# Layer 1's attention: the output weight's low part moved from GpSimd to VectorE, and the group weights in four raw slots

**Profiler page.** How to read it: one execution, slowest core, us unless ns; L and a number is a source line. 1 busy time by engine, 2 the same in 40 slices (tenths; PEclk the granted TensorE clock), 3 DMA queues, 4 the chain that set the end, 5 groups by cost and what they waited for, 6 DMA issues and landing times.

```text
span 417.3 us, 6678 instructions; the slowest of 8 cores (412.6 to 417.3 us)
## 1 busy us (share of the span) xinstructions
PE 339.2 (81%) x2274; PEld 295.8 (71%) x2274; DVE 310.3 (74%) x754; ACT 249.2 (60%) x475; POOL 170.9 (41%) x205
## 2 busy tenths in 40 slices
PE   0846795996998998987699996889999999862597
PEld 0724684986997897887599995567787778641375
DVE  2589999588788968663678967977889888714862
ACT  1332566765677777765368854666778676532363
POOL 2398687256536422002000002246566665613125
PEclk9975898899899999999599999699999999877589
DMA  7810201200004001002144544114442241305200
GB/s 202 268 45 1 102 2 50 102 0 2 2 0 152 1 2 52 0 2 101 20 166 132 214 146 165 29 71 153 152 150 76 91 167 62 119 1 197 102 2 6
DMA packets 8865, 34.50 MB, mean 83 GB/s; under 512 B 1472, under 2 KB 2048, under 8 KB 7424
## 3 DMA queue, kind: packets, MB, share of 16 engines
q1 hardware_dynamic: 8832, 34.08, 24.1%
HBM read 33.95 MB, written 0.07 MB: 81 GB/s over the span
## 4 chain that ended last, share of the span: by engine, by line
PE 48%; DVE 24%; issue 12%; POOL 5%; ACT 4%; DMA 4%; SPq 2%; DVEq 0%; POOLq 0%; ACTq 0%
PE PS L184 11%; PE PS L185 10%; PE PS L186 10%; PE PS L551 3%; PE PS L669 3%; PE PS L681 3%; DVE PT_lo L1301 2%; DVE KN L1278 2%; POOL rr L1816 2%; DMA mu<-in_mask_up 2%; DMA W_raw<-in_w_groups 2%; DVE MX L1377 2%; DVE KN L1288 2%; DVE KN L1277 1%; SPq L387 1%
## 5 line engine op out<-in xcount | busy, mean ns | idle before, releaser
L908 ACT ACTIVATE prob<-PS,NM,RQ 128x640 f32<-128x640 f32 (+1 forms) x32 | 30.0, 937 | 11.2 <-DVE NM L1380 11.0
L894 ACT ACTIVATE prob<-prob,RC 128x640 f32<-128x640 f32 (+1 forms) x32 | 28.2, 882 | 12.9 <-DVE RC L1296 12.8
L1816 POOL TENSOR_TENSOR rr<-vv,vec 128x2 f32<-128x2 f32 (+1 forms) x44 | 33.8, 769 | 3.4
L1558 DVE TENSOR_SCALAR KN<-KN,mv,rr 128x128 f32<-128x128 f32 (+1 forms) x64 | 31.8, 546 | 3.1 <-POOL rr L1816 3.0
L1301 DVE TENSOR_TENSOR PT_lo<-PS,PT_hi 128x640 fp32r<-128x640 f32 (+1 forms) x32 | 28.4, 887 | 7.2 <-ACT PT_hi L888 7.1
L1377 DVE TENSOR_REDUCE MX<-PS 128x1 f32<-128x640 f32 (+1 forms) x32 | 28.2, 882 | 4.9 <-PE PS L542 4.8
L551 PE MATMUL PS<-ident,prob 128*128 128x128 f32 x176 | 26.0, 285 | 7.0 <-DVE PT_lo L1301 7.0
L184 PE MATMUL PS<-W_hi,ctx_hi 128*128 128x256 f32 x96 | 29.5, 307 | 2.1 <-DVE ctx_lo L1333 1.2
L184 PE MATMUL PS<-PT_hi,V_hi 128*128 128x256 f32 x96 | 29.7, 309 | 1.4 <-DVE PT_lo L1301 1.3
L1799 POOL TENSOR_SCALAR ln_v<-mv 128x2 f32<-128x2 f32 (+1 forms) x4 | 0.8, 190 | 71.2 <-DVE mv L1187 71.2
L184 PE MATMUL PS<-W_hi,QT_hi 128*128 128x256 f32 (+2 forms) x96 | 29.1, 303 | 0.3 <-DVE QT_lo L1765 0.3
(11 more groups left out here) (270 smaller groups left out, 1222.4 us busy)
## 6 DMA issues: line engine op xcount, KB each, us to landing
W_raw<-in_w_experts SPq DMA_DIRECT2D x8, 1024.0 KB, 5.7
W_raw<-in_w_groups SPq DMA_DIRECT2D x14, 512.0 KB, 6.4
W_raw<-in_w_groups SPq DMA_DIRECT2D x8, 768.0 KB, 5.5
W_raw<-in_w_groups SPq DMA_DIRECT2D x3, 1024.0 KB, 6.0
W_raw<-in_w_experts SPq DMA_DIRECT2D x5, 608.0 KB, 5.3
W_raw<-in_w_groups SPq DMA_DIRECT2D x8, 256.0 KB, 5.6
XS<-in_w_experts SPq DMA_DIRECT2D x2, 608.0 KB, 4.0
V<-in_w_experts SPq DMA_DIRECT2D x1, 608.0 KB, 4.9
```

Of the source, the lines that this page charges most:

```text
L894: nc.scalar.activation(p, p, ACT.Copy, scale=RC[:, u % 4, 0:1]).then_inc(L0["pnorm"], 1)
L908: nc.scalar.activation(probs[t][:, 0:w], PS[:, base:base + w], ACT.Exp, bias=NM[:, u % 4, 0:1], scale=RQ[:, col:col + 1], accum_out=SM[:, ...
L1558: last = nc.vector.tensor_scalar(kn[:, m, :], raw[:, m, :], mv[0:rows_, n % 2, m, 0:1], rr[0:rows_, n % 2, m:m + 1], ALU.subtract, ALU.mult)
L1816: nc.gpsimd.tensor_tensor(root, vv[0:rows_, n % 2, 0:blocks], minus_half[0:rows_, :].broadcast_to([rows_, blocks]), ALU.pow).then_inc(L["r ...
```

**Timings so far.**

| what | value |
| --- | --- |
| median of 3 runs | 418.68 us (417.98 to 427.79) |
| the profiled execution | 419.47 us, its span 417.3 us (8 cores: 412.6 to 417.3) |
| busy, share of the span | PE 339.2 us (81%), VectorE 310.3 (74%), ScalarE 249.2 (60%), GpSimd 170.9 (41%) |
| chain that ended last | PE 48%, VectorE 24%, issue 12%, GpSimd 5%, ScalarE 4%, DMA 4% |
| layer 1's attention in the trace | from about 253 us to 380 us |
| projections of a group's queries (L669) on the chain start at | 262.83, 277.07, then 302.48, 315.34, 328.22, 341.07 us |
| VectorE in one slot, 302.48 to 315.34 us | idle before its instructions 0.7 + 0.4 + 0.3 + 0.2 + 0.1 us |
| ScalarE's waits for the output weight (L982 behind a DMA), 260 to 380 us | 7.7 us in 5, longest 3.2 |

**Reference program.**

```python
def _L1_xattn_ref(...):                       # 16 heads, 8 groups of 2 heads, head size 128
    ln_out = _ln(hidden_states, ln_w, ln_b)
    q = _ln(_fp8_linear_pertensor(ln_out, wq, wq_scale, q_in_scale).reshape(b, s, g, hpg, d), qln_w, qln_b)
    k = _ln(_fp8_linear_pertensor(ln_out, wk, wk_scale, k_in_scale).reshape(b, s, g, d), kln_w, kln_b)
    v = _fp8_linear_pertensor(ln_out, wv, wv_scale, v_in_scale).reshape(b, s, g, d)
    core = _gqa(q, k, v).reshape(b, s, nh * d)
    qx = _ln(_fp8_linear_pertensor(ln_out, wqx, wqx_scale, qx_in_scale).reshape(b, s, g, hpg, d), qxln_w, qxln_b)
    kx, vx = jnp.split(jnp.einsum('bsi,oi->bso', cond, w_kv_x), 2, axis=-1)
    xout = _gqa(qx, _ln(kx.reshape(b, sc, g, d), kxln_w, kxln_b), vx.reshape(b, sc, g, d)).reshape(b, s, nh * d)
    catq = _div_clamp_fp8(jnp.concatenate([core, xout], axis=-1), proj_smooth)
    return jnp.einsum('bsi,oi->bso', catq, wproj) * (proj_in_scale * proj_w_scale)

x = x + _L0_xattn_ref(_layernorm(x), ctx_2048, ...)
x = x + _L0_ffn_ref(_layernorm(x), ...)       # 8 experts
x = x + _L1_xattn_ref(_layernorm(x), ctx_2048, ...)
x = x + _L1_ffn_ref(_layernorm(x), ...)       # 8 groups of experts
```

**Patch.**

`wo_lo1` goes from GpSimd's program to VectorE's, between the clipping of the group before and the maximum of the scores (`max1`). A new tensor `G_raw`, in the place of layer 0's attention tensors, has two more raw slots for a group's weights, so that groups rotate over four. Groups 0 and 1 are loaded between layer 0's experts, groups 2 and 3 when the last of these experts is split, and each later group when the group four before it is used up. Layer 1's eight experts get a slot each, in these same four slots. Every use of a raw slot goes through `group_raw(i, a, z)`, and the semaphores of the three parts are four instead of two.

```diff
@@ -57,9 +57,7 @@
 FW = G_DN + 2 * H
 NE1 = G1 * GS
-F_SLOTS = 6
-F_AFTER = (("proj", 4 * GROUPS1 - 4), ("proj", 4 * GROUPS1), ("proj", 4 * GROUPS1), ("outt", GROUPS1),
-           ("wo_lo", GROUPS1 - 1), ("wo_lo", GROUPS1))
+F_AFTER = tuple(after for g in range(GROUPS1 - 4, GROUPS1) for after in (("proj", 4 * g + 4), ("wo_lo", g + 1)))
 V_KNORM, V_QLN, V_QXLN, V_KLN, V_KXLN = 0, 1, 3, 5, 7
@@ -257,6 +255,7 @@
             PT = Split(sb0("PT_hi", [P, 2, KEY_TILES, T], F32R), sb0("PT_lo", [P, 2, KEY_TILES, T], F32R))
             OT = Split(sb0("OT_hi", [P, 2, 4, T], F32R), sb0("OT_lo", [P, 2, 4, T], F32R))
         K1, Q1 = sb("K1", [P, 2, KEYS]), sb("Q1", [P, 2, T])
+        G_raw = sb("G_raw", [P, 2 * GW])
         PS = stack.enter_context(nc.psum_tensor("PS", [P, 8 * BANK], F32))
@@ -285,9 +284,7 @@
         UP1, DN1 = HC * 2 * I1, 2 * H
-        expert1_slots = (W_raw[:, GW:GW + FW], XS[:, 0:FW], W_raw[:, 0:FW],
-                         V1[:, :, :, :].rearrange("p g k d -> p (g k d)")[:, KEYS + H:KEYS + H + FW],
-                         W_raw[:, GW + FW:GW + 2 * FW], W_raw[:, FW:2 * FW])
+        expert1_slots = tuple(raw[:, at:at + FW] for raw in (G_raw, W_raw) for at in (0, FW, GW, GW + FW))
         def bank(n, width=BANK, rows=P, at=0):
             return PS[0:rows, n * BANK + at:n * BANK + at + width]
...
@@ -353,9 +350,10 @@
             return ((0, 3072), (1024, 2048))[e % 2]
-        def group_raw(i):
-
-            return (i + 1) % 2 * GW
+        def group_raw(i, a, z):
+
+            at = i % 2 * GW
+            return (G_raw, W_raw)[i // 2 % 2][:, at + a:at + z]
         def out_split(i):
@@ -370,7 +368,7 @@
         def expert1(e, a, z):
-            return expert1_slots[e % F_SLOTS][:, a:z]
+            return expert1_slots[e][:, a:z]
         @blk.sync
@@ -399,60 +397,54 @@
                     sp.dma_start(W_raw[:, O0:GW], wg_d[g, :, O0:GW]).then_inc(L0["wo_in"], 16)
             sp.wait_ge(L0["wo_lo"], GROUPS0)
             sp.dma_start(W_raw[:, expert_raw(2):expert_raw(2) + EW], we_d[2]).then_inc(e_in[2], 16)
-            for e in range(3, E0):
+            def load_expert(e):
                 sp.wait_ge(M0["up_lo"], e - 2)
                 sp.wait_ge(M0["dn_lo"], e - 2)
                 sp.dma_start(W_raw[:, expert_raw(e):expert_raw(e) + EW], we_d[e]).then_inc(e_in[e % 3], 16)
+
             def load_context(i):
-                a = group_raw(i)
-                if i >= 2:
-                    sp.wait_ge(L1["c_lo"], i - 1)
-                sp.dma_start(W_raw[:, a:a + KV0], wg_d[GROUPS0 + i, :, 0:KV0]).then_inc(c_in[i % 2], 16)
+                if i >= 4:
+                    sp.wait_ge(L1["c_lo"], i - 3)
+                sp.dma_start(group_raw(i, 0, KV0), wg_d[GROUPS0 + i, :, 0:KV0]).then_inc(c_in[i % 4], 16)
             def load_projections(i):
-                a = group_raw(i)
-                if i >= 2:
-                    sp.wait_ge(L1["proj"], 4 * (i - 2) + 4)
-                sp.dma_start(W_raw[:, a + KV0:a + O0], wg_d[GROUPS0 + i, :, KV0:O0]).then_inc(g_in[i % 2], 16)
+                if i >= 4:
+                    sp.wait_ge(L1["proj"], 4 * (i - 4) + 4)
+                sp.dma_start(group_raw(i, KV0, O0), wg_d[GROUPS0 + i, :, KV0:O0]).then_inc(g_in[i % 4], 16)
             def load_output(i):
-                a = group_raw(i)
-                if i >= 2:
-                    sp.wait_ge(L1["wo_lo"], i - 1)
-                sp.dma_start(W_raw[:, a + O0:a + GW], wg_d[GROUPS0 + i, :, O0:GW]).then_inc(go_in[i % 2], 16)
-
-            def wait_split0(e):
-                sp.wait_ge(M0["up_lo"], e + 1)
-                sp.wait_ge(M0["dn_lo"], e + 1)
-
-
-            wait_split0(E0 - 3)
-            load_context(0)
-            wait_split0(E0 - 2)
-            load_projections(0)
-            load_output(0)
-            wait_split0(E0 - 1)
-            load_context(1)
-            load_projections(1)
-            load_output(1)
+                if i >= 4:
+                    sp.wait_ge(L1["wo_lo"], i - 3)
+                sp.dma_start(group_raw(i, O0, GW), wg_d[GROUPS0 + i, :, O0:GW]).then_inc(go_in[i % 4], 16)
+
+            def load_group(i):
+                load_context(i)
+                load_projections(i)
+                load_output(i)
+
+            load_expert(3)
+            load_expert(4)
+            sp.wait_ge(L0["y"], GROUPS0)
+            load_group(0)
+            load_expert(5)
+            load_expert(6)
+            load_group(1)
+            load_expert(7)
+
+            sp.wait_ge(M0["up_lo"], E0)
+            sp.wait_ge(M0["dn_lo"], E0)
+            load_group(2)
+            load_group(3)
             sp.wait_ge(M0["x_done"], E0)
             for t in range(TT):
                 sp.dma_start(XO[t * OT_ROWS:(t + 1) * OT_ROWS, :], X[0:OT_ROWS, t, :]).then_inc(own_copied, 16)
-            for i in range(2, GROUPS1 + 1):
-                if i < GROUPS1:
-                    load_context(i)
-                    load_projections(i)
-                if i >= 3:
-                    load_output(i - 1)
+            for i in range(4, GROUPS1):
+                load_group(i)
             for e in range(G1):
-                if e < F_SLOTS:
-                    used, count = F_AFTER[e]
-                    sp.wait_ge(L1[used], count)
-                else:
-                    sp.wait_ge(M1["up_lo"], e - F_SLOTS + 1)
-                    sp.wait_ge(M1["dn_lo"], e - F_SLOTS + 1)
+                used, count = F_AFTER[e]
+                sp.wait_ge(L1[used], count)
                 if e >= 4:
                     sp.wait_ge(f_in[e % 4], 16)
                 sp.dma_start(expert1(e, 0, FW), wf_d[e]).then_inc(f_in[e % 4], 16)
...
@@ -978,9 +970,9 @@
                     act.wait_ge(M0["y"], E0)
                 elif i >= 3:
                     act.wait_ge(L1["y"], i - 2)
-                act.wait_ge(go_in[i % 2], 16 * (i // 2 + 1))
+                act.wait_ge(go_in[i % 4], 16 * (i // 4 + 1))
                 nc.scalar.activation(W.hi[:, out_split(i):out_split(i) + 4 * H],
-                                     W_raw[:, group_raw(i) + O0:group_raw(i) + GW], ACT.Copy).then_inc(L1["wo_hi"], 1)
+                                     group_raw(i, O0, GW), ACT.Copy).then_inc(L1["wo_hi"], 1)
             for e in range(E0):
                 if e == E0 - 1:
@@ -1508,9 +1500,9 @@
                     nc.vector.tensor_tensor(a.lo, h, f32(a.hi), ALU.subtract).then_inc(M0["a_lo"], 1)
             def c_lo(i):
-                at, raw = i % 2 * 512, group_raw(i)
+                at = i % 2 * 512
                 dve.wait_ge(L1["c_hi"], i + 1)
-                nc.vector.tensor_tensor(W.lo[:, at:at + 512], W_raw[:, raw:raw + 512], f32(W.hi[:, at:at + 512]),
+                nc.vector.tensor_tensor(W.lo[:, at:at + 512], group_raw(i, 0, 512), f32(W.hi[:, at:at + 512]),
                                         ALU.subtract).then_inc(L1["c_lo"], 1)
             for e in range(E0):
@@ -1528,6 +1520,12 @@
             c_lo(0)
             add_expert0(E0 - 1)
+
+            def wo_lo1(i):
+                at = out_split(i)
+                dve.wait_ge(L1["wo_hi"], i + 1)
+                nc.vector.tensor_tensor(W.lo[:, at:at + 4 * H], group_raw(i, O0, GW), f32(W.hi[:, at:at + 4 * H]),
+                                        ALU.subtract).then_inc(L1["wo_lo"], 1)
             def front1(i, k):
                 n = 4 * i + k
@@ -1664,6 +1662,7 @@
                 if i == -1:
                     quantise_in()
                 if now:
+                    wo_lo1(i)
                     max1(i)
                 if old:
                     power_out1(i - 1)
@@ -1888,12 +1887,6 @@
             norm_rows(norms[1])
-            def wo_lo1(i):
-                at, raw = out_split(i), group_raw(i) + O0
-                pool.wait_ge(L1["wo_hi"], i + 1)
-                nc.gpsimd.tensor_tensor(W.lo[:, at:at + 4 * H], W_raw[:, raw:raw + 4 * H], f32(W.hi[:, at:at + 4 * H]),
-                                        ALU.subtract).then_inc(L1["wo_lo"], 1)
-
             def rstd1(i, k):
                 n = 4 * i + k
                 rows_, blocks = (OWN, 4) if k == 2 else (P, 2)
@@ -1920,8 +1913,6 @@
                 new, now, old = i + 1 < GROUPS1, 0 <= i < GROUPS1, 0 <= i - 1
                 if new and i >= 0:
                     rstd1(i + 1, 0)
-                if now:
-                    wo_lo1(i)
                 if old:
                     quantise_out1(i - 1)
                 if new and i >= 0:
```

More of the change, by code:

```diff
@@ L319, in build @@
         e_in = [sem(f"expert_in{i}") for i in range(3)]
-        c_in = [sem(f"group_context_in{i}") for i in range(2)]
-        g_in = [sem(f"group_in{i}") for i in range(2)]
-        go_in = [sem(f"group_out_in{i}") for i in range(2)]
+        c_in = [sem(f"group_context_in{i}") for i in range(4)]
+        g_in = [sem(f"group_in{i}") for i in range(4)]
+        go_in = [sem(f"group_out_in{i}") for i in range(4)]
         f_in = [sem(f"expert1_in{i}") for i in range(4)]
@@ L646, in project1 @@
```

(16 more changed lines are left out.)

**Predicted.** Layer 1's attention was taken as bound by a chain of waits, 12.85 us per group, with VectorE's stalled normalisation standing out. From 418.7 us, 9 us for the groups and 1 us for transfers gave 408.7 us, range 402 to 414 us.

**After the run.** Run time went down by 0.9%.

The kernel after takes 414.65 us (median of 4 runs, 414.46 to 414.92), the kernel before 418.46 us (median of 4, 417.98 to 427.79). The ratio is 0.991, with a 95% interval of 0.9885 to 0.9934. It is faster, by 0.9%, and its time lies above the range of the prediction. Some executions of a kernel are disturbed (the 427.79 us is one); the ratios, and the times given for the experiments, leave them out, the two medians above do not.

The account below looks back on a forecast made before the run.

Parts of the forecast that it names:

- The stall: Layer 1's attention: GpSimd's output-weight subtraction stretches VectorE's pair of normalisations from 0.60 to 2.45 us, and TensorE stands still behind VectorE.
- a gain of 1.1 us net in each group, 9 us in all: Layer 1's attention, 8 key-value groups: time won by taking the output weight's subtraction off GpSimd, after VectorE's cost for it.
- 1.85 us of stall: Layer 1's attention, per group: VectorE gets back 2.45 - 0.60 us on its normalisations once GpSimd's subtraction is gone.
- 0.75 us of new work that would reach the chain: VectorE, ahead of the maximum: of an estimated 1.3 us for the subtraction, a little over half reaches the chain.
- all of the new work on the chain: Layer 1's attention: if the subtraction's whole 1.3 us falls on the chain, only 4.4 + 1 us are won, 413 us.
- VectorE as full: Layer 1's attention: VectorE, by the profile's table, is nearly full in each slot; a reason given for the 0.75 us.
- The transfers, 1 us: First groups of layer 1: earlier loads into four raw slots take away ScalarE's short waits for output weights, 1 us.
- The way to a slower kernel: Layer 0's experts: groups 0 and 1 queue ahead of experts 5 and 7, 8.5 us each; without slack 17 us, about 426 us.

**Why the prediction was wrong.**

The prediction was 408.7 us, with a range of 402 to 414 us; the kernel took 414.65 us, where it took 418.46 us before.

**The stall was seen rightly, what lay behind it was not.** The prediction said that GpSimd's subtraction of the output weight's low part stops VectorE's normalisations, and TensorE behind them. For VectorE that held: the pair of normalisations went from 2.45 us to 0.60 us. With only the subtraction moved to VectorE, and all transfers as before, the kernel took 0.9885 of the time before (0.9856 to 0.9914), and the whole change 0.991 (0.9885 to 0.9934); the two cannot be told apart. With only the four raw slots it took 1.0029 (1.0002 to 1.0055).

**The step that failed: a gain of 1.1 us net in each group, 9 us in all.** This was 1.85 us of stall less 0.75 us of new work that would reach the chain. Both terms miss. The new work on VectorE cost nothing in the slot: with the subtraction cut from 1024 columns to 4, the slot stayed at 12.40 us, and VectorE waited 1.49 us for TensorE's scores instead of 0.43 us. The worse miss is the 1.85 us, which was taken one for one as time of the slot: even with all of the new work on the chain the prediction had 413 us, less than was measured. While VectorE stood still, TensorE did not stand still behind it; it went on with context projections and scores, and then waited only 0.5 us for the pair. This overlap is what the prediction had wrong. **This is the main cause of the measured outcome: in a slot of 12.86 us TensorE was busy for 12.41 us by the profile, and its matmuls back to back need 12.13 us, so that at most some 0.45 to 0.73 us could be won, whatever was taken off the other engines.** The slot fell by 0.47 us, to 12.39 us. It is held there by another loop that the change does not touch: scores, maximum, exponential and its sum, the context weight's subtraction, the statistics of the queries, their normalisation and turn, the next scores. With the context weight's subtraction cut from 512 to 4 columns the slot fell to 12.13 us, and TensorE was busy for all 12.13 us of it. That is the floor, 0.73 us below the kernel before, and less than the 1.1 us that I took. Nor was VectorE as full as its small idle time in a slot made it look: 1.85 us of its busy time was the stall itself.

**Where the gain did come from.** On core 0 of both kernels the maxima of the scores, which mark the slots, stand 0.41, 0.88 and then four times 0.43 to 0.47 us closer from slot to slot, and the last one 1.48 us closer. (The times between maxima were 12.29, 13.27, 12.85, 12.86, 12.83, 12.84 and 12.24 us before, and 11.88, 12.39, 12.38, 12.39, 12.40, 12.39 and 10.76 us after.) In the last of these slots there is no next group's context to project, TensorE has idle time, and more of the stall is felt: 1.48 us of some 2 us (2.62 us for a pair that takes 0.60 us alone). The pair and TensorE's wait for it, kernel before, core 0:

```profile
357.78 2.62 DVE L1558 TENSOR_SCALAR KN<-SQ,mv,rr 128x128 f32<-128x128 f32 x2
...
360.46 0.44 PE L697 MATMUL PS<-ident,KN 128*128 128x128 f32 x2 [1.17 <-DVE KN L1558]
```

Over the eight cores the seven slots went from 89.54 to 84.59 us on average; 0.6 us of this is a lower clock in the last slot of four cores before the change, not the stall. The other slots of core 0 won 0.4 to 0.5 us each, but for the second, whose further 0.4 us is a wait for a transfer that the four raw slots took away.

**The transfers, 1 us.** The prediction put 1 us down to ScalarE's waits for output weights in the first groups, which the four raw slots were to take away. They do: with two raw slots and the subtraction on VectorE, four of eight cores needed 85.9 to 86.4 us for the seven slots instead of 84.5 to 84.7 us, 0.8 us on average over the cores. But the expert stage took it back (next paragraph). The 0.9 us by which the start of the layer, ahead of the first maximum, got shorter (22.35 to 21.44 us) is another matter: it was won as well with two raw slots and only the subtraction moved, so it is the first stall and no transfer.

**The way to a slower kernel.** The prediction also named a cost: two groups' weights now go into the queue ahead of layer 0's experts, 17 us if the expert stage has no slack for two transfers of 8.5 us. It did happen, at a small size: ScalarE's longest wait for an expert's weights rose from 1.1 to 1.8 us, by core, to 3.2 to 4.7 us, and the stage grew from 33.4 to 34.2 us on average and to 35.0 us on the slowest core. With these two groups loaded behind the last expert it was 33.4 us again. The 17 us was the price without slack, and there was slack: on core 5 the first group was issued 4 us before the expert behind it, so that this expert landed 9.2 us after its own issue instead of 5.8 us, 3.4 us later and not 8.5 us. And ScalarE's waits for experts grew by 6.2 us in all on that core, but the stage by only 1.6 us. This cost and the gain of the four slots are of the same size, and the whole change ends where the move of the subtraction alone does, within what the runs can tell apart.

**The stall itself.** VectorE and GpSimd hold each other up. In the kernel before, two normalisations that began 0.26 us after GpSimd's subtraction of the output weight (285.93 to 288.30 us) ended at 288.64 us, where such a pair takes 0.60 us alone. In the kernel after, the context weight's subtraction still takes 1.18 us, where it took 0.67 us alone; it begins 0.10 us behind the start of a GpSimd instruction that ends at 303.85 us. The Trainium skill, page "SBUF — State Buffer", section "Who interferes with whom", says that a VectorE instruction in a two-port mode and a GpSimd instruction contend for a shared pair of ports, that the first to issue has it for its whole instruction while the other is blocked, and that a VectorE instruction with two inputs in SBUF contends with a GpSimd one that reads SBUF. The trace agrees: both of VectorE's instructions ended 0.34 and 0.55 us behind the end of GpSimd's. The Trainium skill, page "GPSIMD Engine Reference", section "3.1 Elementwise — side-by-side cycle accounting", gives 1.96 as the ratio of GpSimd's time to VectorE's for an fp32 addition at N = 2048. The subtraction of 1024 columns here agrees, with 2.37 / 1.22 = 1.94.

**What to carry to other kernels.**

Before a stall on another engine is priced, take the busy time of the engine that the loop feeds in one turn of that loop, not over the whole span: here 81% over the span was 97% in the slot, and the gain of any repair is bounded by about the rest. Then look for the second longest loop; a stall of 1.85 us gave 0.47 us. Here work moved to an engine cost nothing where that engine waited next for something else, so its place in the order matters more than its length; and the transfers that were made early were not free, since experts that were wanted sooner stood behind them in the queue.

**What the runs showed of the hardware that had not been expected.**

The stretch behind the last maximum has the same instructions on every core and took 11.7 us on some and 15.4 us on others of the same execution. Its rows in the kernel after, core 1 and then core 3:

```profile
358.70:370.40 11.70, 4.48 (x34) 3.86 (x34) 2.84 (x10) 3.22 (x8) 2.78 (x4) 1.00 0.18 54
```

```profile
357.60:373.00 15.40, 8.09 (x34) 7.05 (x34) 2.91 (x11) 3.26 (x8) 2.78 (x4) 0.58 0.14 41
```

VectorE, ScalarE and GpSimd have nearly the same busy time on both; TensorE has 4.48 us at a granted clock of 1.00 (2.4 GHz) and 8.09 us at 0.58, which is the lower level (1.2 GHz) for most of the stretch. In the slots just ahead of it TensorE was busy almost without a break at 1.00; here, on core 1, it is busy for 4.48 of 11.70 us. On core 3 the clock was 0.87 from 357 to 361 us and 0.50 behind that; on core 1 it was 1.00 up to 369 us and 0.69 from there to 373. Since the metric is the slowest core, this spread of 3.7 us is as large as the whole gain of the change (3.8 us), and it has its part in which core is the slowest. So has the stretch up to the first expert's addition, which the change left as it was on average: 216.9 to 220.6 us by core, the longest on core 0, which ended last. What makes a core's clock fall earlier than another's is not settled by these runs.

A small instruction can pay for a large one: in the kernel after GpSimd's two-column operation at 303.81 us took 0.64 us, where it takes 0.20 us alone, while VectorE's subtraction (303.22 to 304.40 us) was under way.
